# Two mixtures of experts in a fused kernel: packed block bounds, scatters on four semaphores, a reordered routing and the expert weights loaded by SyncE

## The diff under test

- Bounds. VectorE packs four neighbouring block bounds into one integer (`PKI`); each engine reads one integer for two experts (for the last two or three as well) and takes it apart with `%` and `//`.
- Mixture 1's scatters. The four half blocks of two consecutive blocks have a semaphore each. A block's two scatters are issued one behind the other, and what is waited for afterwards is the landing of the block before.
- Mixture 2's routing. `weigh(0)` and `rows(0)` (the places of the first 12 tiles) move ahead of shared block 3, `tables()` moves ahead of shared block 5 and `rows(1)` stays in it. `first_low(1)` goes behind shared block 5.
- The first routed block of mixture 2 is turned on TensorE within the last shared block, at its fourth hidden chunk, and split there.
- The weights of mixture 2's experts are issued by SyncE, between its fetches of `XG`.

```diff
-def experts(eng, m, body):
+def experts(eng, m, body, edges):
     pairs = (m.E - 2) // 2
     with eng.Fori(0, pairs) as i:
-        body(2 * i + 1, 1, i + 1)
-        body(2 * i + 2, 0, i + 2)
-    for q in range(2 * pairs + 1, m.E + 1):
-        body(q, q % 2, q // 2 + 1)
+        a, b, c, _ = edges(eng, 2 * i)
+        body(2 * i + 1, 1, i + 1, a, b)
+        body(2 * i + 2, 0, i + 2, b, c)
+    e = edges(eng, 2 * pairs)
+    for k, q in enumerate(range(2 * pairs + 1, m.E + 1)):
+        body(q, q % 2, q // 2 + 1, e[k], e[k + 1])
...
-        def block_range(eng, m, q):
-
-            return table(eng, SBI, q - 1, 0, m.blocks), table(eng, SBI, q, 0, m.blocks)
+        def edges_of(eng, e):
+
+
+            v = table(eng, PKI, e, 0, 64 ** 4 - 1)
+            return v % 64, v // 64 % 64, v // 4096 % 64, v // 262144
...
             def load_blocks(m, f):
 
+                sp.wait_ge(f["w2s"], 5)
+                load_first1(sp, 1)
+                load_second1(sp, 1)
                 sp.wait_ge(f["tables"], 1)
...
+                sp.wait_ge(r0["w1l"], M0.E + 1)
+                load_first1(sp, 2)
                 sp.wait_ge(f["pad"], 16 * m.E)
...
                     with sp.Fori(0, n_blocks) as i:
-                        into(xr1[bass.ds((q - 1) * REGION + i * BLK, BLK), :], first + i)
-                experts(sp, m, expert)
+                        into(xr1[bass.ds((q - 1) * REGION + i * BLK, BLK), :], lo + i)
+                    if not isinstance(q, int) or q < m.E:
+                        sp.wait_ge(r0["w2l"], M0.E + q)
+                        load_second1(sp, q + 1)
+                    if not isinstance(q, int) or q < m.E - 1:
+                        sp.wait_ge(r0["w1l"], M0.E + q + 1)
+                        load_first1(sp, q + 2)
+                experts(sp, m, expert, edges_of)
...
-                def expert(q, par, n):
-                    if not isinstance(q, int) or q < m.E:
-                        pool.wait_ge(r0["w2l"], M0.E + q)
-                        waiting(q, 7)
-                        load_second1(pool, q + 1)
-                    if not isinstance(q, int) or q < m.E - 1:
-                        pool.wait_ge(r0["w1l"], M0.E + q + 1)
-                        waiting(q, 6)
-                        load_first1(pool, q + 2)
-                    lo, hi = block_range(pool, m, q)
+                def expert(q, par, n, lo, hi):
                     with pool.Fori(lo, hi) as r:
...
-            def put0(r, par):
-
-                moved = (r0["moved0"], r0["moved1"])
+            free0 = ((r0["free00"], r0["free01"]), (r0["free10"], r0["free11"]))
+
+            def landed(par, n):
+
                 for i in range(NI):
-                    if i == 0:
-                        pool.wait_ge(r0["yd"], r + B + 1)
-                    pool.wait_ge(moved[i], 16 * (r + 1))
-                    pool.wait_ge(r0["carried"], NI * r + i + 1)
-                    carry(6).then_inc(r0["carried"], 1)
+                    pool.wait_ge(free0[par][i], 16 * n)
+                carry(6).then_inc(r0["carried"], 1)
+
+            def put0(r, par, n):
+
+                pool.wait_ge(r0["yd"], r + B + 1)
+                pool.wait_ge(r0["carried"], r + 1)
+                carry(10)
+                for i in range(NI):
                     pool.indirect_dma_start(out=yt, out_offset=bass.IndirectOffsetOnAxis(ap=IDX0[:, par, i:i + 1], axis=0),
-                                            in_=Y0[:, par, i, :], in_offset=None).then_inc(moved[i], 16)
+                                            in_=Y0[:, par, i, :], in_offset=None).then_inc(free0[par][i], 16)
+                landed(1 - par, n)
...
                     for hc in range(m.HC):
+                        if hc == 3 and isinstance(b, int) and b == B - 1:
+
+                            pe.wait_ge(f["xg"], 16)
+                            turn(pX, XG, f["xt"])
                         output_parts(b, 0, hc, hc == 0)
...
-                with pe.Fori(5, B) as b:
+                with pe.Fori(5, B - 1) as b:
                     shared(b)
-
-                pe.wait_ge(f["xg"], 16)
-                turn(pX, XG, f["xt"])
+                shared(B - 1)
...
                 index(0)
-                shared(2, [(mark, 0)])
-                weigh(0)
+                shared(2, [(mark, 0), (weigh, 0)])
+                rows(0)
                 mix_logits(m, f, B - 1)
-                shared(3, [(rows, 0)])
+                shared(3)
                 pick(1)
                 index(1)
                 shared(4, [(mark, 1), (weigh, 1)])
+                dve.wait_ge(f["ranked"], 2)
+                tables()
+                shared(5, [(rows, 1)])
                 first_low(1, 1)
-                shared(5, [(rows, 1)])
-                tables()
                 shared(6)
```

More of the change, by code:

```diff
@@ L158, in program @@
         mhalf = sb("mhalf", [P, NI])
-        rest = sb("rest", [P, 10])
+        rest = sb("rest", [P, 12])
         st = [sb(f"st{k}", [P, 2, NI, 6]) for k in range(3)]
@@ L193, in program @@
         SBI = sb("SBI", [P, CE + 1], I32)
+        PK2 = sb("PK2", [P, CE])
+        PKI = sb("PKI", [P, CE], I32)
         SLOT = sb("SLOT", [P, T, CE])
@@ L251, in logits_of @@
         def logits_of(m, b):
-            return bank[6][:, 0:NI * CE] if m.n == 0 and isinstance(b, int) and b == B - 1 else pL
+            return bank[6][:, 0:NI * CE] if isinstance(b, int) and b == B - 1 else pL
         def stage(prefix, names):
@@ L264, in program @@
         f0 = stage("mix0", MIX)
-        r0 = stage("ex0", "xg0 xg1 xt0 pad b2 w1h w1l w2h w2l h hT hL y yd meta carried moved0 moved1 g0 g1 sum")
+        r0 = stage("ex0", "xg0 xg1 xt0 pad b2 w1h w1l w2h w2l h hT hL y yd meta carried free00 free01 free10 free11 g0 g1 sum")
         f1 = stage("mix1", MIX + "yread hL pad room cw bw stored moved0 moved1 carried sq ve2 rstd2 xh")
@@ L408, in into @@
                     sp.dma_start(XG[:, 1, :], src[P:BLK, :]).then_inc(r0["xg1"], 16)
-                def expert(q, par, n):
-                    first, n_blocks = table(sp, SBI, q - 1, 0, M0.blocks), table(sp, NBI, q - 1, 1, B * S // BLK)
+                def expert(q, par, n, lo, hi):
+                    n_blocks = table(sp, NBI, q - 1, 1, B * S // BLK)
                     with sp.Fori(0, n_blocks) as i:
-                        into(xr0[bass.ds((q - 1) * REGION + i * BLK, BLK), :], first + i)
+                        into(xr0[bass.ds((q - 1) * REGION + i * BLK, BLK), :], lo + i)
                     if not isinstance(q, int):
@@ L417, in expert @@
                         sp.wait_ge(r0["pad"], 16 * M0.E)
-                experts(sp, M0, expert)
+                experts(sp, M0, expert, edges_of)
                 total = table(sp, SBI, M0.E, 1, M0.blocks)
@@ L436, in into, with expert @@
                     sp.dma_start(XG[:], tiles(src)).then_inc(f["xg"], 16)
-                def expert(q, par, n):
-                    first, n_blocks = table(sp, SBI, q - 1, 0, m.blocks), table(sp, NBI, q - 1, 1, B * S // BLK)
+                def expert(q, par, n, lo, hi):
+                    n_blocks = table(sp, NBI, q - 1, 1, B * S // BLK)
                     with sp.Fori(0, n_blocks) as i:
-                        into(xr1[bass.ds((q - 1) * REGION + i * BLK, BLK), :], first + i)
-                experts(sp, m, expert)
+                        into(xr1[bass.ds((q - 1) * REGION + i * BLK, BLK), :], lo + i)
[6 more added lines that the diff above has]
+                experts(sp, m, expert, edges_of)
                 total = table(sp, SBI, m.E, 1, m.blocks)
@@ L458, in fetch0 @@
                     sp.dma_start(G[:, b % 2, NI * k:NI * (k + 1), :], tiles(rows)).then_inc((r0["g0"], r0["g1"])[b % 2], 16)
-            sp.wait_ge(r0["carried"], 2 * NI * table(sp, SBI, CE, 1, M0.blocks // 2) + NI + 1)
+            sp.wait_ge(r0["carried"], 2 * table(sp, SBI, CE, 1, M0.blocks // 2) + 2)
             for b in range(3):
@@ L540, in _ @@
                 pool.dma_start(out[B * S + i * P:B * S + (i + 1) * P, :], PAD[:, 0, 0:D]).then_inc(done, 16)
-            for i, done in enumerate((r0["moved0"], r0["moved1"])):
+            for i, done in enumerate((r0["free10"], r0["free11"])):
                 first = SPARE_ROW + i * P
@@ L566, in blocks @@
                 moved = (f["moved0"], f["moved1"])
-                pool.wait_ge(f["w2s"], 5)
-                load_first1(pool, 1)
-                load_second1(pool, 1)
                 send(m, f, 0, *GROUPS[1][0])
-                pool.wait_ge(r0["w1l"], M0.E + 1)
-                load_first1(pool, 2)
                 send(m, f, 1, *GROUPS[1][1])
@@ L601, in expert @@
                                 in_=Y[:, i, :], in_offset=None, compute_op=ALU.add).then_inc(moved[i], 16)
-                experts(pool, m, expert)
+                experts(pool, m, expert, edges_of)
                 total = table(pool, SBI, m.E, 1, m.blocks)
@@ L628, in _ @@
             with pool.Fori(0, pairs) as i:
[L629 to L634, removed]
```

(43 more changed lines are left out.)

## What the kernel has to compute

```python
def mixture1(xt):                      # xt: [2048, 256], layer-normed
    shared = relu(xt @ sW1 + sb1) @ sW2 + sb2
    top_p, top_i = top_k(softmax(xt @ router_W + router_b), 3)
    h = relu(einsum('nd,edh->neh', xt, eW1) + eb1)     # 15 experts, 256 -> 256
    ye = einsum('neh,ehd->ned', h, eW2) + eb2
    return shared + einsum('ned,ne->nd', ye, cw)       # cw: top_p at top_i, else 0

def mixture2(x):                       # RMS-normed in it
    shared = relu(n @ sw1 + sb1) @ sw2 + sb2           # 256 -> 1024 -> 256
    scores, idx = top_k(sigmoid(n @ router_w.T), 2); w = scores / sum(scores)
    h = relu(einsum('td,edh->teh', n, ew1) + eb1)      # 8 experts, 256 -> 1024
    return shared + einsum('teo,te->to', einsum('teh,eho->teo', h, ew2) + eb2, comb)

x = x + tanh(g[0]) * attention1(layernorm(x), ctx)     # projections, softmax, layer norm
x = x + tanh(g[1]) * mixture1(layernorm(x))
x = x + tanh(g[2]) * attention2(layernorm(x), ctx)     # no projections
x = x + tanh(g[3]) * mixture2(layernorm(x))
```

## The kernel as it stood

| | value |
|---|---|
| median of 3 runs | 801.14 us (800.15 to 804.48) |
| the profiled execution's own time | 803.49 us |
| its span | 801.9 us |
| granted TensorE clock, mean | 0.935 |
| PE busy | 667.6 us (83%) |
| DVE busy | 469.8 us (59%) |
| ACT busy | 424.2 us (53%) |
| POOL busy | 331.6 us (41%) |

### One profiled run, no edit

The page is one execution under the profiler, slowest core; times in us unless marked ns, Lnnn a source line. Parts: engine busy times, 40 slices in busy tenths (PEclk is TensorE's granted clock), DMA queues, the critical chain, the costliest instruction groups (busy, mean ns, idle before and its releaser), DMA issues.

```text
span 801.9 us, 16615 instructions
## 1 busy us (share of the span) xinstructions
PE 667.6 (83%) x4689; PEld 611.6 (76%) x4690; DVE 469.8 (59%) x1355; ACT 424.2 (53%) x1003; POOL 331.6 (41%) x459
## 2 busy tenths in 40 slices
PE   4889876798788988807777799996999999969994
PEld 3677765686677877705566799996999999969994
DVE  1475957533666666636776556763575656645662
ACT  3355533234555555506754564644676567656762
POOL 2123266672445564621333200783263536433533
PEclk9999987799999999967888999998999999989998
DMA  6600021444655455563320300357362625562422
GB/s 179 232 27 14 27 76 70 175 147 137 223 186 188 140 189 180 155 219 105 106 65 13 114 26 14 114 190 235 92 154 42 165 40 143 106 206 40 107 48 26
DMA packets 66819, 94.62 MB, mean 118 GB/s; under 512 B 7399, under 2 KB 57181, under 8 KB 66525
## 3 DMA queue, kind: packets, MB, share of 16 engines
q0 software_dynamic: 17312, 42.87, 19.2%
q1 hardware_dynamic: 40221, 42.37, 17.2%
q10 hardware_dynamic: 9248, 8.92, 3.6%
HBM read 60.60 MB, written 33.54 MB: 117 GB/s over the span
## 4 chain that ended last, share of the span: by engine, by line
PE 46%; POOL 13%; DMA 11%; issue 10%; DVE 9%; ACT 5%; SPq 3%; DVEq 1%; ACTq 1%; POOLq 0%
PE YY L908 14%; PE bank L898 12%; POOL xr L534 10%; DMA XG<-xr 4%; PE YY L669 4%; PE YY L835 4%; PE bank L669 4%; PE bank L827 3%; DMA yt<-Y,IDX 2%; PE bank L662 2%; PE bank L655 2%; DMA CTXS<-in_ctx 2%; DMA W1S<-in_L_ffn_ew 1%; DMA MI<-in_mask_Bx1xS_ik 1%; PE bank L844 1%
## 5 line engine op out<-in xcount | busy, mean ns | idle before, releaser
L1228 ACT ACTIVATE hH<-bank,BCOL 128x256 fp32r<-128x256 f32 x216 | 109.8, 508 | 80.1 <-PE bank L898 67.3
L495 POOL TENSOR_TENSOR rest<-mhalf 128x1 f32<-128x1 f32 x120 | 47.7, 399 | 197.4 <-DVE Y L1818 117.6
L1739 DVE TENSOR_TENSOR hL<-hF,hH 128x256 fp32r<-128x256 f32 x216 | 89.6, 425 | 57.6 <-ACT hF L1228 56.2
L534 POOL DMA_INDIRECT xr<-XNR,POSI x80 | 84.3, 1054 | 79.8 <-DVE POSI L1508 56.0
L1228 ACT ACTIVATE hF<-bank,BCOL 128x256 f32<-128x256 f32 x216 | 110.9, 513 | 0.0
L898 PE MATMUL bank<-xgH,even_w1h 128*128 128x256 f32 x288 | 81.0, 290 | 11.0 <-ACT hF L1228 8.4
L898 PE MATMUL bank<-xgH,even_w1l 128*128 128x256 f32 x288 | 78.9, 283 | 0.0
L599 POOL DMA_INDIRECT out_x<-Y,IDX x38 | 70.9, 1867 | 13.0 <-DVE Y L1818 8.4
L908 PE MATMUL YY<-even_w2h,hH 128*128 128x256 f32 x288 | 75.1, 285 | 0.0
L898 PE MATMUL bank<-xgL,even_w1h 128*128 128x256 f32 x288 | 72.1, 284 | 3.0 <-DVE xgL L1871 3.0
L908 PE MATMUL YY<-even_w2l,hH 128*128 128x256 f32 x288 | 74.3, 282 | 0.0
(11 more groups left out here) (258 smaller groups left out, 1882.2 us busy)
## 6 DMA issues: line engine op xcount, KB each, us to landing
XG<-xr SPq DMA_DIRECT2D x66, 136.0 KB
W1S<-in_L_ffn_ew POOLq DMA_DIRECT2D x8, 1024.0 KB, 8.7
W2S<-in_L_ffn_ew POOLq DMA_DIRECT2D x8, 1024.0 KB, 6.7
xr<-PAD SPq DMA_DIRECT2D x23, 272.0 KB
G<-yt SPq DMA_DIRECT2D x24, 256.0 KB, 3.5
XG<-xr SPq DMA_DIRECT2D x20, 272.0 KB, 2.8
CTXS<-in_ctx SPq DMA_DIRECT2D x16, 256.0 KB, 2.7
W1S<-in_L_ffn_eW ACTq DMA_DIRECT2D x13, 256.0 KB, 2.7
```

The costliest lines, as they stand in the source:

```text
L495: return pool.tensor_tensor(rest[:, cell:cell + 1], mhalf[:, 0:1], mhalf[:, 0:1], ALU.add)
L534: pool.indirect_dma_start(out=(xr0, xr1)[m.n], out_offset=bass.IndirectOffsetOnAxis(ap=POSI[:, k, t:t + 1], axis=0), in_=XNR[:, t, :], in_ ...
L1228: return act.activation(dst, pH[hc % m.hidden][:, 0:BLK], ACT.Relu, bias=cols(L + "sb1", q * m.HC + hc))
L1739: dve.tensor_tensor(hL[:, hc, :], hF[:, hc % m.hidden, :], hH[:, hc, :].bitcast(F32), ALU.subtract).then_inc(f["hL"], 1)
```

## A guess before measuring

It took TensorE and its sequencer to bound mixture 1's routed blocks, scatters its end and mixture 2's start, and a late first matrix a later stall; 6 + 4 + 7 + 2 = 19 us off 801 us gave 782 us, range 770 to 794 us.

## On the chip

Change in run time: +1.4%.

The changed kernel took 814.30 us (median of 4 runs, 808.45 to 818.74), the kernel before, measured beside it, 802.76 us (4 runs, 800.15 to 804.48). The ratio is 1.014 with a 95% interval of 1.0095 to 1.0184: slower by 1.4%, where 782 us was forecast. The profiled execution took 812.31 us, its span is 810.6 us, 8.7 us more than the span before.

A forecast was written before the change was run, and what follows sets the result against it.

The forecast's parts named there:

- 4 us saved where mixture 1 ends: Mixture 1's end: a half block's scatter took 6.08 us, the second's 2.40 us behind it; issued together, about 4 us sooner.
- 6 us for packed bounds: Mixture 1's routed blocks: a pair's two gaps shrink from 2.9 to about 1.8 us, 8 us in all, 6 us counted.
- the 7 us: Mixture 2's first routed block: places known about 10 us sooner save TensorE's 5.8 us wait and some 1.5 us of turning and splitting.
- the danger: Mixture 2: with SyncE issuing weights, the next block's fetch queues behind up to 2 MB of them.
- 2 us of a 6.2 us stall: Mixture 2: TensorE's stall behind a late first matrix; SyncE issues it sooner, but a fetch queues behind weights, so 2 us counted.
- 4 us were counted: Mixture 2: SyncE can issue the first matrix, issued at 697.06 us because GpSimd was busy with scatters, some 4 us sooner.
- The strongest slower case: Mixture 2: XG fetches behind weights stall TensorE 8 us at three or four experts, 28 us against 17 us gained, about 812 us.

## Afterwards

### Why the prediction was wrong

The prediction was 782 us, faster, with a range of 770 to 794 us; the kernel took 814.3 us against 802.8 us. The main cause is the new scatter handshake of mixture 1. It sends VectorE the signal for its next result only behind the issue of both of GpSimd's scatters. With that signal moved between the two scatters, and nothing else altered, the changed kernel took 803.0 us instead of 814.3 us; with the old handshake put back it took 805.7 us; and the new handshake alone in the kernel before made it slower, 808.4 us against 802.6 us.

- **The new handshake was priced by its end alone.** The prediction counted 4 us saved where mixture 1 ends, because the last two half blocks are scattered side by side. From the last block result to the first gather it took 6.6 us instead of 8.7 us, 2.1 us saved, but not for that reason. The prediction read a scatter of 6.08 us and one of 2.40 us as the two halves of the last block, the second held up by the first. They are not: GpSimd's own rows of the kernel before (start us, us, operation, wait ahead of it) are below. The 6.08 us belong to the block before the last one (issued at 338.46 us), and GpSimd stood 3.78 us for them before it issued the last block's two halves, 2.2 us apart. What was saved is this wait, and the saving goes with the place of the signal that made the loss: with the signal between the two scatters the end took 10.3 us. With the old handshake put back it took 10.9 us, so that the same handshake varied by 2.2 us between two kernels. What the prediction left out is the same code's work in the 32 blocks ahead. VectorE's waits for GpSimd at the index copy rose from 1.9 to 22.0 us, a block of the same expert took 4.5 us by a loop of VectorE and GpSimd, and the routed stretch went from 144.8 to 159.0 us. This is the step that failed most.

```profile
344.70 0.19 POOL L495 TENSOR_TENSOR rest<-mhalf 128x1 f32<-128x1 f32 x1 [3.78 <-DMA yt<-Y,IDX]
345.46 0.98 POOL L624 DMA_INDIRECT yt<-Y,IDX  x1 [0.57 <-issue]
346.46 0.21 POOL L495 TENSOR_TENSOR rest<-mhalf 128x1 f32<-128x1 f32 x1
347.65 0.98 POOL L624 DMA_INDIRECT yt<-Y,IDX  x1 [0.98 <-issue]
```

- **Mixture 1 was held to be bound by TensorE and its sequencer.** The prediction read 21.5 us of issue gaps, 15 of them, as time to be had, and counted 6 us for packed bounds. The gaps did shrink, to 7.4 us, but TensorE's waits for ScalarE rose from 3.2 to 19.3 us. With the old handshake and packed bounds the stretch took 144.4 us against 144.8 us: 0.4 us instead of 6; with the new handshake, packed bounds and the signal between the scatters it took 146.8 us. At a change of expert the changed kernel's chain of waits runs beside TensorE's gap, through VectorE's result, its split of the second weights, ScalarE's two weight issues and an activation (rows below: start us, us, what). ScalarE sat idle for 2.5 to 2.6 us at three such changes before, and for 2.7 to 3.4 us at three after. That this chain is why nothing was gained is read from these rows; no run took it apart.

```profile
206.56 0.18 DVE Y L1715
...
207.21 0.65 DVE mix_even_w2l L1690
208.02 0.39 ACTq L326
208.50 0.43 ACTq L327
...
209.83 0.37 ACT hF L1183
```

- **The wait for mixture 2's first block did go, but the 7 us did not arrive.** The scatters of the rows did end sooner, as forecast: the last was issued 78.3 us behind the first shared result instead of 88.0 us. The 5.8 us wait of TensorE for the first routed block, and one of 1.0 us for its split, are gone. In their place VectorE waited 6.5 us for the store of the last shared block (5.47 us under way) before it could start on the experts, and TensorE lost part of that again: up to 1.9 us in a wait for VectorE and 2.1 us in one for ScalarE. From its first shared result to the end, mixture 2 took 342.7 us after and 342.6 us before, and from 550 us on TensorE's waits sum to 13.8 us in both: 6.2, 5.8, 1.0, 0.6 and 0.2 us before, 7.9, 3.8 and 2.1 us after.
- **Weights by SyncE: the danger was seen, its size and half of its reason were not.** The prediction gave 2 us of a 6.2 us stall as gained, since the next fetch of rows queues behind up to 2 MB of weights. The first matrix was issued 5.1 us behind the last block result (692.95 to 698.00 us) instead of 8.2 us (688.84 to 697.06 us): 3.2 us sooner, where 4 us were counted. But the fetch for the next expert's first block was issued only at 699.61 us, 10.4 us after its buffer was free (689.23 us), because SyncE stood in its program at the two weight loads ahead of it, for buffers that VectorE was still reading (15.7 and 1.0 us). In the kernel before such a fetch was issued at 685.41 us, 0.5 us behind the start of the copy that frees the buffer. The fetch then took 8.48 us where the median is 2.8 us, and TensorE, out of work from 700.22 us, waited 7.9 us. As an estimate from these numbers: issued at 689.23 us, even 8.48 us would have ended at 697.7 us, before TensorE ran out; issued at 699.61 us, 2.8 us would have ended at 702.4 us and left a wait of 2.2 us. So the prediction's term lacked the late issue, and 1.7 us were lost at that place and not 2 gained. The slow fetch itself fits a queue that is worked off in order: it landed at 708.09 us, 0.5 us behind the 1 MB matrix issued 1.6 us ahead of it. By the Trainium skill, "DMA: Bandwidth & Descriptors", section "Queues, rings and completion order", descriptors of one hardware queue are consumed in order on each DMA engine; the trace agrees as far as it goes, with these two landings. It is not the only way to such a time: in the kernel before, one fetch took 8.78 us although the weights went by GpSimd's queue.
- **The strongest slower case was the wrong one.** The prediction gave about 812 us, near the measured time, for fetches stalled behind weights at three or four experts. TensorE stalled for a fetch at one expert, 7.9 us. With the weights back on GpSimd the kernel took 816.5 us, so the move was not what made it slow.

What stays open: without the handshake's loss the rest of the change brought nothing that was measured: with the signal between the scatters 803.0 us against 802.6 us (ratio 1.001, 0.9975 to 1.0044), with the old handshake 805.7 us (ratio 1.0045, 1.0011 to 1.008). That the first of these is level with the kernel before is a sum of unlike parts: against the kernel before, the routed stretch of mixture 1 is 2.0 us longer (146.8 us, at a granted clock of 0.96 instead of 0.98), its end 1.6 us and mixture 2 another 1.6 us, while the start is 0.9 us and the gather and attention 2 are 4.2 us shorter. The handshake's cost against a kernel without its loss was 11.3 us in the changed kernel and 5.9 us in the kernel before by medians, while the profiles show 14.2 and 12.9 us for the routed stretch of these two against before. Part of the gap is the gather and attention 2, which took 104.7 to 108.9 us with the same code at a granted clock of 0.79 to 0.85; no run isolates why.

### What to carry to other kernels

In a handshake of double buffers, write down the full loop: who frees the buffer, what that engine must first issue or wait for, and who waits for the signal. A signal belongs behind the landing that it reports and ahead of work that it doesn't report; here its place was worth 11.3 us of 814.3 us. And before an engine's gaps of issue are counted as gain, look for the other chain that ends at the same instruction: with the old handshake and packed bounds the gaps fell from 21.5 to 6.3 us and the stretch became 0.4 us shorter. And where one engine issues two kinds of transfers, what it waits for ahead of one delays the other: here a fetch whose buffer was free left 10.4 us late.

### What the runs showed of the hardware

- A scatter of 128 rows kept GpSimd busy for about 1 us (median 0.98 us) with a mean of 0.3 us ahead of it (18.2 us for 56 scatters of the changed kernel), and landed 2.4 to 6.1 us after its issue in the kernel before. Waiting for both halves of the block before ahead of the first scatter cost GpSimd 38.6 us in 25 waits; waiting between the two, 0.5 us in the same 150 us. The Trainium skill, "DMA: Bandwidth & Descriptors", section "Anatomy of one DMA", says that DMA engines do not wait on semaphores and that every such wait is held by the issuing sequencer; these two runs agree: it is GpSimd that stood still for the 38.6 us.
- Reading one packed integer for two experts in place of two loads for each took about two thirds of TensorE's issue gaps away (21.5 us before, 7.4 us after; with the old bounds alone put back into the changed kernel 19.5 us). ScalarE's idle time ahead of its first activation at a change of expert did not get shorter (2.5 to 2.6 us before, 2.7 to 3.4 us after, three changes each).
- SyncE stood 15.7 us at a weight load whose buffer was in use, and the fetch behind it in its program left 10.4 us after its own buffer was free.
